# Two self attentions: heads in pairs, output products inside the loop, the last query projections behind the first scores

**Trace summary.** How to read it: one execution, slowest core, us unless ns; L and a number is a source line. 1 busy time by engine, 2 the same in 40 slices (tenths; PEclk the granted TensorE clock), 3 DMA queues, 4 the chain that set the end, 5 groups by cost and what they waited for, 6 DMA issues and landing times. The chain is left out here.

```text
span 1538.4 us, 26965 instructions
## 1 busy us (share of the span) xinstructions
PE 1448.2 (94%) x10737; PEld 880.5 (57%) x10737; DVE 1150.6 (75%) x1594; ACT 957.2 (62%) x1754; POOL 108.5 (7%) x99
## 2 busy tenths in 40 slices
PE   2999999999999999995998999999988999998998
PEld 1533333333333333332457999999867744577997
DVE  5999999999999999944376666666585556745665
ACT  1288888888888888885274555555345414735553
POOL 8201111111111111000000000000000000000000
PEclk9999999999999999998999999999999999998999
DMA  7334455554444444317205545454295051002551
GB/s 169 101 55 98 102 145 136 136 136 109 109 108 104 102 98 106 54 31 94 82 1 212 226 168 201 168 200 171 103 369 219 1 219 62 1 1 69 208 189 69
DMA packets 35166, 189.72 MB, mean 123 GB/s; under 512 B 7624, under 2 KB 8048, under 8 KB 23024
## 3 DMA queue, kind: packets, MB, share of 16 engines
q1 hardware_dynamic: 34864, 188.01, 40.9%
q10 hardware_dynamic: 192, 0.20, 0.1%
HBM read 163.50 MB, written 21.54 MB: 120 GB/s over the span
## 5 line engine op out<-in xcount | busy, mean ns | idle before, releaser
L408 DVE TENSOR_REDUCE pm<-bank 128x1 f32<-128x1024 f32 x512 | 621.8, 1223 | 32.1 <-PE bank L484 29.7
L454 ACT ACTIVATE probs<-bank 128x512 f32<-128x512 f32 x1024 | 550.6, 599 | 62.0 <-PE bank L501 2.4
L484 PE MATMUL bank<-kst,qst 50*128 50x512 f32 x1024 | 371.9, 460 | 29.2 <-DMA kst<-kscratch 22.7
L501 PE MATMUL bank<-qst,kst 50*128 50x512 f32 x1024 | 368.1, 447 | 4.0 <-DVE pm L408 0.8
L514 PE MATMUL bank<-probs,vext 128*32 128x256 f32 x3840 | 306.5, 391 | 1.9
L501 PEld LDWEIGHTS bank<-qst,kst 50*128 50x128 f32 x1024 | 151.1, 184 | 215.8 <-ACT probs L454 196.1
L1093 PE MATMUL bank<-e_xhi,e_hi 128*128 128x256 f32 (+1 forms) x784 | 223.2, 285 | 2.8 <-DVE e_lo L1034 2.5
L1093 PE MATMUL bank<-e_xhi,e_lo 128*128 128x256 f32 (+1 forms) x784 | 223.3, 285 | 0.0
L1093 PE MATMUL bank<-e_xlo,e_hi 128*128 128x256 f32 (+1 forms) x784 | 223.2, 285 | 0.0
L514 PEld LDWEIGHTS bank<-probs,vext 128*32 128x32 f32 x3840 | 76.0, 107 | 172.8 <-issue 96.5
L484 PEld LDWEIGHTS bank<-kst,qst 50*128 50x128 f32 x1024 | 149.1, 189 | 43.9 <-DMA kst<-kscratch 22.7
(11 more groups left out here) (208 smaller groups left out, 1593.4 us busy)
## 6 DMA issues: line engine op xcount, KB each, us to landing
raw<-wall SPq DMA_DIRECT2D x34, 1536.0 KB, 6.5
kst<-kscratch SPq DMA_DIRECT2D x192, 128.0 KB, 4.4
raw<-wall SPq DMA_DIRECT2D x10, 2304.0 KB, 8.6
kscratch<-ksplit SPq DMA_DIRECT2D x16, 1024.0 KB, 4.1
kraw<-ctx_rows SPq DMA_DIRECT2D x16, 512.0 KB, 4.1
vraw<-ctx_vt SPq DMA_DIRECT2D x16, 512.0 KB, 4.7
ctxT<-ctxT SPq DMA_DIRECT2D x8, 1024.0 KB, 11.6
nat<-ctx_chunks SPq DMA_DIRECT2D x6, 1024.0 KB, 22.2
```

What stands on the lines that cost most here:

```text
L408: nc.vector.tensor_reduce(pm[:, h % 2, r % 4, r // 4:r // 4 + 1], bank[:, 2 * (r % 2):2 * (r % 2) + 2, :], AX.XY, ALU.max).then_inc(pre_re ...
L454: nc.scalar.activation(probs[:, (XT * h + n) % PR, :], bank[:, bank_of(h, n), :], ACT.Exp, scale=XSCALE).then_inc(probs_ready, 1)
L484: ins = nc.tensor.matmul(bank[:, 2 * (r % 2) + j, :], qst[64 * j:64 * j + KR, h, tt * P:tt * P + P], kst[64 * j:64 * j + KR, h % 2, c * 51 ...
L501: nc.tensor.matmul(bank[:, bank_of(h, n), :], kst[64 * j:64 * j + KR, h % 2, m * P:m * P + P], qst[64 * j:64 * j + KR, h, :], start=True, ...
```

**Starting point.**

| what | us |
|---|---|
| median of 3 runs | 1540.9 (1535.76 to 1541.25) |
| the profiled execution: its time, its span | 1540.19, 1538.4 |
| TensorE busy | 1448.2 (94%) |
| VectorE busy | 1150.6 (75%) |
| ScalarE busy | 957.2 (62%) |
| output products of the second self attention, each of three groups | 12.6, 12.5, 12.5 |

**Task.**

```python
q = rope(xn @ Wq.T + bq)            # 256 x (heads * dk)
k = rope(xn @ Wk.T + bk)
v = xn @ Wv.T + bv                  # 256 x 512
s = q_h @ k_h.T / sqrt(dk)          # per head, 256 x 256
p = softmax(where(causal, s, -inf))
x = x + concat_h(p @ v_h) @ Wo.T + bo
```

**Modification.** The loops step over pairs of heads. The scores of two heads, which lie on different partitions, are issued alternately, and so are their value products, which write different partitions. The buffers of maxima, sums and turned probabilities become four deep, that of the scores six (SR). The output products of a block of 128 channels are issued in the loop, two steps behind its last value product. In the second self attention (late = 2) the last two jobs, the last 512 query columns, are projected behind the scores of the first two pairs, and the last three rotations on VectorE and the last four turns (with TE = 6) come in the loop too. The fillers in the first steps and ahead of the turns of probabilities are given by fills. Some tiles lie elsewhere.

```diff
-SR = 5
+SR = 6
...
+            def scores(m):
+                if m >= 1:
+                    pe.wait_ge(maxed, 4 * m)
+                q, kt = 2 * m // per, kv_tile_of(2 * m)
+                if q % 4 == 0 and 2 * m % per == 0:
+                    pe.wait_ge(turn_copied, 4 + q // 2)
+                for n in (2 * m, 2 * m + 1):
+                    r0 = dk * (n % per)
+                    nc.tensor.matmul(bank[:, n % 2, 0:P], qT[r0:r0 + dk, q, 0:P], kT[r0:r0 + dk, kt, 0:P], start=True, stop=True)
+                for n in (2 * m, 2 * m + 1):
+                    r0 = dk * (n % per)
+                    nc.tensor.matmul(bank[:, n % 2, P:3 * P], qT[r0:r0 + dk, q, P:T], kT[r0:r0 + dk, kt, :],
+                                     start=True, stop=True).then_inc(s_ready, 1)
+
+            def turn_probs(n, fill):
                 pe.wait_ge(normed, n + 1)
                 if n >= 2:
                     pe.wait_ge(pt_copied, n - 1)
+                keep_busy(g, fill, 2 + n % 2)
                 for f in range(3):
                     ins = nc.tensor.transpose(bank[:, 2 + n % 2, f * P:f * P + P], soft[:, n % SR, f * P:f * P + P], g.ident[:, :])
                 ins.then_inc(p_turned, 1)
 
-            def values(n):
-                pe.wait_ge(pt_copied, n + 1)
-                q, r0, v0 = n // per, dk * (n % per), v_col_of(n)
-                if n % per == 0 and q >= 2:
+            def values(m):
+                pe.wait_ge(pt_copied, 2 * m + 2)
+                q = 2 * m // per
+                if 2 * m % per == 0 and q >= 2:
                     pe.wait_ge(ao_lo, q - 1)
-                b = bank[r0:r0 + dk, 4 + q % 2, :]
-                nc.tensor.matmul(b[:, 0:T], vtok[:, 0, v0:v0 + dk], turned_sb[:, n % 2, 0:T], start=True, stop=False)
-                nc.tensor.matmul(b[:, P:T], vtok[:, 1, v0:v0 + dk], turned_sb[:, n % 2, T:3 * P],
-                                 start=False, stop=True).then_inc(pv_done, 1)
-
-            for n in range(heads + SR):
-                if n < heads:
-                    scores(n)
-                    if n < SR:
-                        keep_busy(6)
-                if 0 <= n - SR + 1 < heads:
-                    turn_probs(n - SR + 1)
-                if 0 <= n - SR < heads:
-                    values(n - SR)
-
-            pe.wait_ge(wo_lo, q_tiles)
-            for a in range(TA):
-                for q in range(q_tiles):
-                    if a == 0 and q in (0, q_tiles - 1):
-                        pe.wait_ge(ao_lo, q_tiles if q else q_tiles - 1)
+                if m == 0:
+                    pe.wait_ge(turn_copied, RJ - late)
+                for t, cols, keys in ((0, slice(0, T), slice(0, T)), (1, slice(P, T), slice(T, 3 * P))):
+                    for n in (2 * m, 2 * m + 1):
+                        r0, v0 = dk * (n % per), v_col_of(n)
+                        ins = nc.tensor.matmul(bank[r0:r0 + dk, 4 + q % 2, cols], vtok[:, t, v0:v0 + dk], turned_sb[n % 4][:, keys],
+                                               start=t == 0, stop=t == 1)
+                        if t == 1:
+                            ins.then_inc(pv_done, 1)
+
+            def output(q):
+                if q == 0:
+                    pe.wait_ge(turn_copied, RJ)
+                pe.wait_ge(wo_lo, q + 1)
+                pe.wait_ge(ao_lo, q + 1)
+                for a in range(TA):
                     cols = slice(a * P, a * P + P)
-                    for n, (l, r) in enumerate(((aohi, wo_high), (aolo, wo_high), (aohi, wo_rest))):
-                        ins = nc.tensor.matmul(bank[:, 6 + a, :], l[:, q, cols], r[:, q, :],
+                    high, rest = wo_high[:, wo_slot(q), :], wo_rest[:, q, :]
+                    for n, (l, r) in enumerate(((aohi, high), (aolo, high), (aohi, rest))):
+                        ins = nc.tensor.matmul(bank[:, 6 + a, :], l[:, q, cols], r,
                                                start=q == 0 and n == 0, stop=q == q_tiles - 1 and n == 2)
-                ins.then_inc(out_done, 1)
+                    if q == q_tiles - 1:
+                        ins.then_inc(out_done, 1)
...
+            r = 0
+            for j in range(EARLY):
+                may_project(j)
+                project(j, range(DC))
+                while r < RJ and rot_jobs[r] <= j - 2:
+                    turn(r)
+                    r += 1
+            if not late:
+                for r in range(r, RJ):
+                    turn(r)
+                    keep_busy(g, 6, 7)
+            pe.wait_ge(v_copied, TA)
+
+            for i in range(NP + 5):
+                if late and 0 <= i - 1 < RJ - TE:
+                    turn(TE + i - 1)
+                if i < NP:
+                    scores(i)
+                if i < late:
+                    may_project(EARLY + i)
+                    project(EARLY + i, range(DC))
+                elif i < 3:
+                    if late:
+                        pe.wait_ge(rotated, RJ - 1)
+                    keep_busy(g, fills[0], 7 if not late else 2)
+                if 0 <= i - 2 < NP:
+                    fill = fills[1] if i < 6 else fills[2]
+                    turn_probs(2 * i - 4, fill)
+                    turn_probs(2 * i - 3, fill)
+                if 0 <= i - 3 < NP:
+                    values(i - 3)
+                if ends_tile(i - 5):
+                    output(2 * (i - 5) // per)
...
+                    mask_max(2 * i)
+                    mask_max(2 * i + 1)
+                if 0 <= i - 1 < NP:
+                    invert(2 * i - 2)
+                    invert(2 * i - 1)
+                if RE + i < RJ:
+                    rotate(RE + i)
+                if ends_tile(i - 4):
+                    rest_ao(2 * (i - 4) // per)
+                if i >= 2 and wo_tile_at(i - 2) is not None:
+                    rest_wo(wo_tile_at(i - 2))
+                if ahead and 2 <= i < 10:
+                    rest_ahead(i - 2)
...
@@ ScalarE @@
+            for r in range(TE if late else RJ):
+                copy_turn(r)
+            for i in range(NP + 5):
+                if late and 0 <= i - 1 < RJ - TE:
+                    copy_turn(TE + i - 1)
+                if i < NP:
+                    exps(2 * i)
+                    exps(2 * i + 1)
+                if 0 <= i - 2 < NP:
+                    copy_turned(2 * i - 4)
+                    copy_turned(2 * i - 3)
+                if ends_tile(i - 3):
+                    high_ao(i - 3)
+                if wo_tile_at(i) is not None:
+                    high_wo(wo_tile_at(i))
+                if ahead and 1 <= i < 9:
+                    high_ahead(i - 1)
...
@@ calls: first self attention, then the second @@
+                   [at(44 + 1.5 * n, f"a0_turned{n}", [P, 3 * P]) for n in range(4)], 0, (0, 1, 2, 3, 0, 1), (4, 5, 4, 5), (8, 2, 2), lambda q: q, 0,
+                   [at(kib, f"a1_turned{n}", [P, 3 * P]) for n, kib in enumerate((126, 127.5, 180, 181.5))], 2, (0, 1, 2, 3, 0, 1, 2, 3, 6, 7, 2, 6), (4, 5, 4, 5, 4, 5, 4, 5, 7, 6), (8, 2, 0),
+                   lambda q: (q + 7) % 16, 9, [smalls, (bias1_loaded, 16), (qkv1_loaded, 48)],
```

More of the change, by code:

```diff
@@ L113, in setup @@
     g.std = sb("std", [P, TA, 1])
-    g.small = sb("head_sums", [P, 4, 2])
-    g.rden = sb("head_rden", [P, 2, 2])
+    g.small = sb("head_sums", [P, 8, 2])
+    g.rden = sb("head_rden", [P, 4, 2])
     g.warm = sb("warm", [P, 1])
@@ L604, in self_attention @@
 def self_attention(g, k, name, heads, dk, q_tiles, kv_tile_of, v_col_of, pairs, w, wo_high, wo_rest, table, kw, bias, area_at,
-                   loaded, wo_loaded, first_loads, later_loads, ahead=None):
+                   turned_sb, late, job_banks, turn_banks, fills, wo_slot, wo_early, loaded, wo_loaded, first_loads, later_loads, ahead=None):
     nc, sem, bank, X = g.nc, g.sem, g.bank, g.X
@@ L616, in self_attention @@
     NQ = q_tiles * P
+    NP = heads // 2
     jobs = [("k", 0, a) for a in range(TA)] + [("v", 0, a) for a in range(TA)]
     jobs += [("q", c, a) for c in range(NQ // 512) for a in range(TA)]
+    J = len(jobs)
+    EARLY = J - late
     at = lambda kib, what, shape: area_at(kib, f"{name}_{what}", shape)
@@ L628, in self_attention @@
     soft = at(2 * kib + 24, "soft", [P, SR, 3 * P])
-    turned_sb = rot[:, 0:2].rearrange("p a b n -> p (a b n)")[:, 0:2 * 3 * P].rearrange("p (r n) -> p r n", r=2)
     aohi = area_at(0, f"{name}_aohi", [P, q_tiles, T], F32R)
     aolo = area_at(kib + 20, f"{name}_aolo", [P, q_tiles, T], F32R)
[L633 to L636, removed]
+    nmax = g.small[:, 0:4]
+    denom = g.small[:, 4:8]
     rden = g.rden
@@ L660, in self_attention, with ends_tile, wo_tile_at @@
     v_jobs = [j for j, (kind, c, a) in enumerate(jobs) if kind == "v"]
+    RJ = len(rot_jobs)
+    RE = RJ - late - (1 if late else 0)
+    TE = RE - (1 if late else 0)
+    def ends_tile(m):
+        return 0 <= m < NP and (2 * m + 2) % per == 0
+    def wo_tile_at(i):
+        return i * q_tiles // NP if i < NP and i * q_tiles % NP == 0 else None
```

(109 more changed lines are left out.)

**Forecast.** The prediction took TensorE to set the pace where the change acts, in the second self attention, and ScalarE to bound the first; 1540.9 - 19 - 5 - 4 = 1513 us, range 1499 to 1530.

**Outcome.** The edit saved 2.5% of the run time.

The changed kernel took 1501.43 us (1499.78 to 1502.33, 4 runs) against 1540.49 us (1535.76 to 1541.25, 4 runs) of the kernel before on the same chip: ratio 0.9751, interval 0.973 to 0.9773. That is 39 us less, 11 more than the 28 forecast, inside the range given (1499 to 1530), near its lower end.

What follows compares the result with a forecast made beforehand.

Steps and rivals of the forecast that it cites:

- output products that go into the loop: Second self attention: the 22 us of output products behind the loop shrink to about 3, 19 us off the path.
- late projections: Second self attention: two projections, 7 us, replace filler products ahead of the loop; rotations pay part back, 5 us kept.
- the first self attention: Bound by ScalarE, so pairs bring nothing; four output tiles (5.5 us) go under, less new fillers: 4 us.
- The forecast's sum for the loop: Second self attention: the loop keeps its 70 us, the 22 us behind it shrink to about 3: 19 us gained.
- a pair with them: Second self attention: scores 0.95, turning 1.1, values 0.9, output products 1.4: 4.3 us, as two heads take now.
- The floor of the other engines: Second self attention: VectorE and ScalarE, busy 4.11 and 4.12 of 5 us, could do a head in about 1.8 us.
- The way to the other side: One loop: pairs not side by side, waits lower the clock, 20 to 30 us at half pace; about 1552 us; slower 0.04.

**Why the forecast came true, and which steps were off.**

The forecast was 1513 us from 1540.9, as 19 us for output products that go into the loop, 5 for late projections and 4 for the first self attention. The kernel took 1501.4. The mechanism was as forecast: products of two heads side by side make room in the loop for the output products. The sizes were not: by the profiles the loop and what lies behind it gave 25.4 us, the late projections 4.8, the stretch ahead of that loop another 2, the first self attention 5.1 and the stages without a change 1.4, of which the clock's part is luck.

**The main cause.** TensorE set the pace of the loop over heads in the second self attention, and the products of two heads that use different rows or different columns of its array run side by side when they stand next to each other. The scores of two heads take 0.85 us, the time of one head before, the value products 0.80. With one turn of probabilities (three products of full width) put between the heads of a pair, and all else of the change kept, the kernel took 1528.4 instead of 1501.4 us (0.9936 and 0.9751 of the kernel before on the same chip) and a pair 5.83 instead of 4.04 us: 23.5 of the 32.3 us that this stage gained hang on heads that stand next to each other. Part of that is not overlap but the more frequent change between kinds of product. Three turns take 0.47 us there and six in a row 0.81, so 128 columns cost 0.11 us, and the scores or the values of one head 6 x 0.11 = 0.68; by this estimate 1.36 of the 1.79 us a pair are overlap, some three quarters. Two heads one after the other would need at least 1.36 us for their scores, so that their 0.85 us cannot come from saved changes alone. The Trainium skill states in "TensorEngine Tiling (Array Packing)", Tiling Modes, that tiles operate independently and load weights and multiply in parallel. By that rule the second head of a pair is nearly free, and the trace agrees: 0.85 us for two heads as for one.

**The forecast's sum for the loop.** It held the loop at its 70 us and cut the 22 us of output products behind it to 3. Both terms were off, on opposite sides. With the late projections alone put back (so that they do not blur the loop) the stretch from the first scores to those of the last pair fell from 65.9 to 57.4 us, and what lies behind fell from 33.8 to 16.9. That is 8.5 + 16.9 = 25.4 us instead of 19. The loop shrank for two reasons. The first output product comes only in the sixth step, and until then a pair costs 2.7 to 4.2 us, since it is without them. And a pair with them took 4.04 and not 4.3: six turns in a row take 0.81 us (the forecast gave 1.1), scores and values 0.1 less each than forecast, the output products 1.58 and not 1.4. The part behind the loop also holds the last pairs' way through the engines, which does not vanish: 16.9 us went and not 19.

**The floor of the other engines.** The forecast took 1.8 us a head from the busy times. With the output products alone behind the loop, a pair took 3.36 us, 1.68 a head, ScalarE busy 5.00 of 5 us and VectorE 4.89. It was ScalarE's floor and lower than said. This is why pairs alone are worth so much: with no late projection and all output products behind the loop the kernel still took 1520.8 us, and the stage 138.2 instead of 158.6. The place of the output products, which the forecast called the whole gain of the loop, brought 6.9 us on top of that and the late projections 4.8.

**The late projections.** The forecast said 7 us leave the stretch ahead of the loop and 5 stay gained. With late projections undone alone, the first scores came 12.8 us later and the loop was 8.0 us shorter, so 4.8 us net. The net was right. What left ahead of the loop was more than two projections: four turns, two groups of fillers and a wait for a rotation of 1.46 us left with them, and the first six steps paid 8.0 of it back, 6.1 of that in the first three. Another 2 us ahead of the loop came with the rest of the change: a wait for a transfer 1.1 us shorter (why stays open) and four filler products less.

**The first self attention.** 4 us were forecast and 5.1 measured. With output products behind the loop in both attentions it took 79.6 us instead of 77.5, and with the heads of a pair kept apart 80.2, although there the granted clock did not fall in this stage, as it did in the changed kernel (below). So 2.7 us hang on side by side products there too (one profile each), where the forecast said that pairs bring nothing. It called this stage bound by ScalarE, busy 4.63 of 5 us, but in the same stretch TensorE was busy 4.79.

**Nothing in the forecast** stood for the second experts, whose code is the same: 149.8 us before, 145.5 after. Their clock differs, and that is told in the last section. The first cross attention and the first experts, also untouched, were 1.7 and 1.2 us longer. The first varied from 729.0 to 733.2 us over the eight profiles. The second took 303.1 to 303.3 us in all seven kernels with pairs and 301.9 in the kernel before, so that 1.2 us seems to come with the change; why stays open. These terms sum to -1.4 us.

**The way to the other side** that the forecast named, waits in a loop that bring the clock down, did happen, in the first self attention: TensorE waited 1.46 us for VectorE's maxima and 0.86 us for a copy, and the granted clock was 0.69, then 0.50 (the lower level) from 789 to 793 us. The waits (timeline of TensorE) and two stretches of that stage in the changed kernel (length; busy time of PE, PEld, DVE, ACT, POOL; clock, DMA share, GB/s):

```profile
786.93 0.49 PE L719 MATMUL bank<-a_kT,a_qT 32*128 32x128 f32 x4 [1.46 <-DVE head_sums L844]
...
788.72 1.01 PE L176 MATMUL bank<-identb 128*128 128x512 bf16 x2 [0.86 <-ACT a_turned L935]
```

```profile
787.00:789.00 2.00, 1.14 (x9) 0.59 (x10) 1.96 (x7) 2.00 (x9) 0.00 (x0) 0.69 0.00 0
789.00:791.00 2.00, 2.00 (x7) 1.19 (x6) 1.96 (x12) 1.70 (x6) 0.00 (x0) 0.50 0.00 0
```

It lasted about 7 us, not a whole loop, and the stage was shorter all the same. Nor did the first half of that forecast hold, that the pairs would not run side by side.

**What to carry to other kernels.**

Where a product uses half of TensorE's rows or columns, issue its partner directly behind it, on the other half and with its own output bank or partitions; the order inside the group made no difference here (0.87 against 0.85 us for two heads' scores), but a turn of three full-width products between the two undid it. Then ask what floor the next engine sets: here it was ScalarE at 3.36 us a pair, and the gap up to it is what other TensorE work can fill, of which only the excess shows. Work moved from ahead of a pipeline into its first steps, where fillers ran, can pay back most of what it seems to gain (8.0 of 12.8 us here), so look at the net.

**What the runs showed of the hardware.**

A stage with the same code took 145.5 or 149.8 us, and in the profiles the length goes with what the clock did in it. Two stretches of the second experts, first before, then after the change (columns as above; the clock is the third number from the end):

```profile
1397.00:1399.00 2.00, 2.00 (x11) 2.00 (x11) 1.89 (x2) 1.62 (x2) 0.00 (x0) 0.50 0.00 0
...
1401.00:1403.00 2.00, 2.00 (x12) 2.00 (x11) 1.69 (x11) 0.54 (x1) 0.00 (x0) 0.50 0.01 4
```

```profile
1366.00:1368.00 2.00, 2.00 (x19) 2.00 (x18) 1.69 (x11) 0.82 (x2) 0.00 (x0) 1.00 0.00 0
...
1372.00:1374.00 2.00, 2.00 (x12) 2.00 (x11) 2.00 (x3) 1.62 (x2) 0.00 (x0) 0.50 0.74 194
```

Both kernels idle TensorE for the same 2.59 us on its way from the fillers to the turns of this stage (first before, then after the change):

```profile
1393.12 1.11 PE L184 MATMUL bank<-ident,xn 128*128 128x128 f32 x8 [2.59 <-DVE xn L152]
```

```profile
1358.62 1.11 PE L184 MATMUL bank<-ident,xn 128*128 128x128 f32 x8 [2.59 <-DVE xn L152]
```

Before, the clock then stood at the lower level, 1.2 GHz, for about 10 us from 1394.3 on. After, it stayed at 2.4 GHz, and fell only at the end of a later gap of 2.50 us, for about 3 us from 1371.4 on. Before, a second drop of about 3 us followed at 1411, behind a gap of 2.50 us too. The profiles without late projections, with and without the output products behind the loop, show this long drop too (149.7 and 149.8 us). Those with only the order inside a pair changed, or only the output products behind the loop, show the single short one (145.4 and 145.5). The two with the heads of a pair kept apart show two short ones (146.4 and 146.5). So up to 4.3 of the 39 us come from where the drop fell, and not from less work. What decides it was not settled: it was not the late projections alone, since a kernel without them also had 146.5. Nor need it be the change at all: on one chip eleven runs of the unchanged kernel before lie in two bunches, six of 1535.6 to 1537.0 us at a mean granted clock of 0.987 to 0.989 and five of 1539.2 to 1542.9 us at 0.984 to 0.987. The Trainium skill, "TensorE: Matmul & The Clock Gate", Part 1, states that how many matmuls run at the low clock varies from run to run of one kernel, with the gate's phase at the kernel's start; the two bunches fit that, but no run here moved the phase alone.
